# The high halves of q cast by ScalarE instead of VectorE for the first seven pairs

**Profiler page.** How to read it: one execution, slowest core, us unless ns; L and a number is a source line. 1 busy time by engine, 2 the same in 40 slices (tenths; PEclk the granted TensorE clock), 3 DMA queues, 4 the chain that set the end, 5 groups by cost and what they waited for, 6 DMA issues and landing times.

```text
span 497.0 us, 13852 instructions
## 1 busy us (share of the span) xinstructions
PE 459.7 (92%) x5504; PEld 394.9 (79%) x5504; DVE 344.4 (69%) x784; ACT 266.2 (54%) x586; POOL 307.8 (62%) x647
## 2 busy tenths in 40 slices
PE   2576788998999999999999999999999999999997
PEld 2565665787988898889988898889988898779887
DVE  5767877777578867787678867787678866753441
ACT  3446666655466635664466635764466635651340
POOL 1777675677567765777567755777567756741340
PEclk9869889999999999999999999999999999999999
DMA  6288876245455336434465437334464335310101
GB/s 205 84 147 134 130 120 150 56 86 87 87 128 84 66 66 116 75 69 86 87 128 86 68 68 116 75 63 86 87 129 65 65 56 88 65 30 1 44 0 44
DMA packets 117136, 42.58 MB, mean 86 GB/s; under 512 B 102992, under 2 KB 116304, under 8 KB 117072
## 3 DMA queue, kind: packets, MB, share of 16 engines
q1 hardware_dynamic: 112800, 37.50, 42.5%
q10 hardware_dynamic: 4272, 4.20, 2.7%
HBM read 12.32 MB, written 4.19 MB: 33 GB/s over the span
## 4 chain that ended last, share of the span: by engine, by line
PE 75%; POOL 6%; DVE 5%; DMA 4%; issue 4%; SPq 2%; ACT 2%; POOLq 0%; DVEq 0%; ACTq 0%
PE bank L402 22%; PE bank L404 19%; PE bank L403 19%; PE bank L474 5%; PE bank L459 4%; PE bank L484 2%; PE bank L492 2%; DMA kT<-kz 2%; SPq L331 1%; POOL nt L1153 1%; POOL nt L1155 1%; POOL nt L1151 1%; PE bank L413 1%; PE bank L416 1%; DMA stage<-w_qkv 1%
## 5 line engine op out<-in xcount | busy, mean ns | idle before, releaser
L1173 POOL TENSOR_TENSOR h_lo<-hb,h_hi 128x512 fp32r<-128x512 f32 x64 | 83.4, 1309 | 52.2 <-ACT h_hi L697 52.1
L402 PE MATMUL bank<-yT_hi,wup_hi 128*128 128x512 f32 x256 | 105.8, 413 | 0.5 <-DVE hb L938 0.4
L404 PE MATMUL bank<-yT_hi,wup_lo 128*128 128x512 f32 x256 | 101.1, 395 | 0.0
L403 PE MATMUL bank<-yT_lo,wup_hi 128*128 128x512 f32 x256 | 100.7, 393 | 0.0
L402 PE MATMUL bank<-wdn_hi,h_hi 128*128 128x256 f32 x256 | 74.3, 290 | 0.1
L637 ACT ACTIVATE p<-bank 128x512 f32<-128x512 f32 x128 | 69.2, 596 | 8.4 <-PE bank L459 8.3
L404 PE MATMUL bank<-wdn_hi,h_lo 128*128 128x256 f32 x256 | 71.9, 281 | 0.0
L403 PE MATMUL bank<-wdn_lo,h_hi 128*128 128x256 f32 x256 | 71.9, 281 | 0.0
L1164 POOL TENSOR_TENSOR kz<-qk,kz 128x256 f16<-128x256 f32 x58 | 43.4, 769 | 45.3 <-ACT kz L676 45.3
L697 ACT ACTIVATE h_hi<-hb 128x512 fp32r<-128x512 f32 x64 | 40.3, 629 | 57.9 <-DVE hb L943 56.7
L402 PE MATMUL bank<-wqkv_hi,tT_hi 128*128 128x256 f32 x192 | 60.2, 313 | 9.6 <-DVE tT_lo L839 5.6
(11 more groups left out here) (73 smaller groups left out, 938.7 us busy)
## 6 DMA issues: line engine op xcount, KB each, us to landing
xbuf<-x SPq DMA_DIRECT2D x32, 128.0 KB, 3.6
cbuf<-ctx_in SPq DMA_DIRECT2D x32, 128.0 KB, 3.0
out<-obuf ACTq DMA_DIRECT2D x7, 512.0 KB, 3.2
stage<-w_up SPq DMA_DIRECT2D x4, 512.0 KB, 4.1
stage<-w_down SPq DMA_DIRECT2D x2, 512.0 KB, 4.6
kT<-kz SPq DMA_TRANSPOSE x58, 4.4
stage<-w_qkv SPq DMA_DIRECT2D x2, 384.0 KB, 4.2
out<-obuf ACTq DMA_DIRECT2D x4, 128.0 KB, 1.7
```

What stands on the lines that cost most here:

```text
L402: mm(o, lh, rh, start=first, stop=False)
L403: mm(o, lh, rl, start=False, stop=False)
L404: return mm(o, ll, rh, start=False, stop=last)
L1173: g.tensor_tensor(h_lo[:, c, :], hb[:, c % 3, :], h_hi[:, c, :].bitcast(F32), ALU.subtract).then_inc(S["h_lo_done"], 1)
```

**Old kernel.**

| | before |
|---|---|
| median of 3 runs | 498.34 us (497.24 to 498.4) |
| profiled execution: time, span | 498.78 us, 497.0 us |
| TensorE busy | 459.7 us (92%) |
| VectorE busy | 344.4 us (69%) |
| ScalarE busy | 266.2 us (54%) |
| GpSimd busy | 307.8 us (62%) |
| TensorE busy in 48 to 60 us, in 96 to 108 us | 7.64 us, 11.99 us |

**Task.**

```python
# in attention: 32 heads of 8 features, 64 keys per sequence
q = x @ Wq.T ; k, v from context
q = _rmsnorm(q); k = _rmsnorm(k)
attn = jax.nn.softmax(einsum('bhnd,bhmd->bhnm', q, k) * scale, axis=-1)
out = einsum('bhnm,bhmd->bhnd', attn, v)
# the block
x = x + tanh(g_xattn[0]) * attention(_layernorm(x), ctx_2048, Wq, Wk, Wv)
x = x + tanh(g_ffn[0]) * ffn(_layernorm(x))      # down(silu(gate) * up), hidden 1024
```

**Patch.** In `fill`, `q_high` of pairs 0 to 6 goes from VectorE's list into ScalarE's, ahead of `k_high` of the same pair. It waits for the same semaphores and writes the same tile. `emit` keeps `q_high` on VectorE for the other pairs.

```diff
+        q32 = qk32[:, 0:DIM].rearrange("p (h d) -> p h d", d=HD).unsqueeze(2).broadcast_to([P, HEADS, 2, HD])
 # ScalarE
+            def q_high(s):
+
+                act.wait_ge(S["norm_done"], s.done())
+                wait(act, qT_done[(s.q - 1) % 2], landed(s.back(1), 16))
+                nc.scalar.activation(q4[:, :, 0:4:2, :], q32, ACT.Copy).then_inc(S["hi_q"], 1)
+
...
                 squares(at(1))
+                q_high(at(0))
                 k_high(at(0))
                 t_hi(at(2))
...
                 t_hi(at(3))
+                q_high(at(1))
                 k_high(at(1))
                 exps(at(0), 0)
...
                 squares(at(3))
+                q_high(at(2))
                 k_high(at(2))
                 take_oT(at(0))
                 take_v(at(2))
...
                 squares(at(4))
+                q_high(at(3))
                 k_high(at(3))
                 y_hi(at(0))
...
                 take_v(at(4))
+                q_high(at(4))
                 k_high(at(4))
...
                 take_v(at(5))
+                q_high(at(5))
                 k_high(at(5))
...
                 exps(at(5), 0)
+                q_high(at(6))
                 k_high(at(6))
 # VectorE
-                q_high(at(0))
                 q_low(at(0))
...
-                q_high(at(1))
                 q_low(at(1))
...
-                q_high(at(2))
                 residual(at(0))
                 q_low(at(2))
...
-                q_high(at(3))
                 normalize(at(1))
                 q_low(at(3))
...
-                q_high(at(4))
                 second_norm(at(1))
                 q_low(at(4))
...
-                q_high(at(5))
                 second_mean(at(3))
...
-                q_high(at(6))
                 q_low(at(6))
```

More of the change, by code:

```diff
@@ L869, in qk_norm @@
                                 rqk[:, :].unsqueeze(2).broadcast_to([P, 2 * HEADS, HD]), ALU.mult).then_inc(S["norm_done"], 1)
-            q32 = qk32[:, 0:DIM].rearrange("p (h d) -> p h d", d=HD).unsqueeze(2).broadcast_to([P, HEADS, 2, HD])
             def q_high(s):
```

**Predicted.** TensorE is busy nearly all the time from about 72 us, so only start-up delay counts: 3.0 us late less 1.2 us given back, some 1.8 us more, making 500.2 us, between 497.9 and 502.6 us.

**After the run.** The kernel now needs 0.59% more time.

The changed kernel takes 500.86 us (median of 6 runs, 500.39 to 502.04), the kernel before 498.19 us (6 runs). The ratio is 1.0059, with a 95% interval of 1.0046 to 1.0072: slower by 0.6%, some 2.7 us by the medians.

The account below looks back on a forecast made before the run.

Parts of the forecast that it names:

- The start-up sets the end: First seven pairs: the change acts only on this start-up, and whatever delays it shifts the end by about as much.
- The price of the cast: The cast leaves VectorE, where it took 444 ns, and costs ScalarE about 632 ns, like a same-shape SBUF copy.
- Pairs 0 and 1: Start-up: pair 0's cast delays VectorE's subtraction for pair 2 about 0.6 us; pair 1's moves its k copies another 0.6 us.
- Pair 2: On ScalarE its cast waits for pair 1's transposed q, landing about 40.7 us, so copies of k start 3.0 us late.
- Given back: VectorE no longer idles 0.75 us for q of pair 3 nor does that 0.43 us cast: about 1.2 us back.
- The other side: ScalarE's idle time hides the casts, pair 1's transpose lands in time, only VectorE's saved 1.2 us counts: 497.1 us.

**Why the prediction was right, and which terms were off.**

**Main cause.** The kernel got slower because ScalarE's list, which runs in a fixed order, got a 0.53 us piece of work in each of the first seven pairs, ahead of instructions on which the start-up hangs. Four runs show it. A copy of the same size that nothing reads, added to ScalarE with the casts left on VectorE, cost 0.39%. With the casts on ScalarE and a second tile that removes the wait for the transpose, the kernel took 0.44% more than the kernel before with the same second tile. With only the casts of pairs 0, 1, 5 and 6, which never waited for a DMA, on ScalarE it lost 0.35%. With each cast behind the high half of k, where ScalarE hardly waited for a DMA, it lost 0.38%. The whole change lost 0.59%.

**The verdict.** The forecast was 500.2 us, between 497.9 and 502.6 us, and most probably slower; measured are 500.86 us.

**The start-up sets the end.** The prediction let the change act on the first seven pairs only and shift the end by about as much. That is right: the delay stands at 2.65 us when pair 7 is normalized (99.10 us against 96.45 us), and the span is 2.4 us longer.

**The price of the cast.** Right. 632 ns were taken from a copy of the same shape; the trace has 628 ns, and back to back the next instruction starts 0.53 us after it. The Trainium skill, page "ScalarE: Activation LUTs", section "What ACT_TABLE_LOAD costs", gives an instruction with immediate scale and bias 186 ns and 0.833 ns per element, with 93 ns of overlap between neighbours; for 512 elements that makes an estimate of 613 ns and 520 ns, and the trace agrees within 3%.

**Pairs 0 and 1.** For each of the two casts 0.6 us of delay were forecast, and that is about right. Less the 0.39 us by which this execution was late before any changed instruction ran, VectorE's subtraction for the transposed input of pair 2 was 0.52 us late and the high half of k of pair 1 1.06 us. But half of the second delay did not arrive at the transposes: GpSimd's low half of k took 1.35 us and not 1.89 us.

**Pair 2, the term that was mis-sized.** The prediction had k of pair 2 3.0 us late: 1.2 us from pairs 0 and 1, 0.6 us by its own cast, and so 1.2 us by the wait for the transposed q of pair 1, with a landing near 40.7 us. The flight of 4.36 us in this was read from pair 3's transpose. Pair 1's was issued 0.94 us late and not 1.2 us and flew 3.86 us, the cast began at 40.05 us, and k was 2.20 us late, of which 0.39 us stem from the start of this execution. More than its size, its weight was wrong: the wait put on ScalarE without any cast cost 0.10% (interval -0.03% to 0.23%), about 0.5 us, though it moved k of pair 2 by 1.36 us. The wait is the smaller part, and by these runs not clear of noise.

**Given back: right in size, by luck.** 1.2 us were forecast, because VectorE would be rid of its wait of 0.75 us for the transposed q of pair 3 and of its cast of 0.43 us. From the normalization of pair 4 to VectorE's subtraction behind it the delay does fall from 2.77 us to 1.60 us. But with the copies that nothing reads added on ScalarE and all casts left on VectorE, it falls there from 2.97 us to 1.78 us, as much without any relief. The wait goes because the normalization comes late enough to find the transpose landed, and the instruction ahead of the subtraction took 0.41 us in both kernels and 0.88 us before. The missing cast itself gained nothing here: VectorE's subtraction had to wait for the one on ScalarE (0.27 us of idle time) and came 1.41 us after the normalization, against 1.39 us with the cast on VectorE.

**What the sum left out.** It had no term for pair 3, whose cast and wait add 0.67 us at the high half of k, and it stopped at pair 4. The casts of pairs 5 and 6 come after the give-back and cost again, 0.52 and 0.55 us: with pair 6's, ScalarE's exponentials are 2.32 us late and the high half of k behind the cast 2.83 us, and the split of the down weights right behind it as much. So an oversized wait and three casts without a term nearly cancelled, and it is luck that the total came within 0.7 us.

**The other side did not come.** That ScalarE, busy 54%, would hide the casts in its idle time was the strongest case for a faster kernel. Its idle time lies for the most part ahead of the inputs of each pair, and the casts come when the inputs are there: ahead of the casts of pairs 0 and 5 ScalarE waits 1.65 and 1.47 us for the normalization, and the next instruction stands right behind each. The Trainium skill, page "Perfetto Trace Analysis", section "Optimizing Scalar/DVE Operations", says that offloading work to ScalarE may make sense where VectorE is saturated. VectorE, busy 69% over the span, was not, and the relief of 2.8 us of busy time bought nothing that the runs show; they agree with the condition.

**What stays open.** How the loss divides over the single pairs. Putting the cast behind the high half of k still lost 0.38%, so the path through k alone is not the explanation; the intervals don't tell its share. Nor is it known whether part of the loss lies ahead of the first cast. Each kernel has one trace, and in the eight traces the normalization of pair 0 starts between 20.69 us (the kernel before) and 21.83 us (with the unread copies added), ahead of everything that was changed; chance from execution to execution and an effect of the kernel can't be told apart by these. From there to the normalization of pair 7 the delay still grows by 2.26 us in the changed kernel and by 1.68 us with the unread copies.

**What to carry to other kernels.**

Before work goes from a fuller engine to an emptier one, read what stands right behind the new place in the receiving engine's list: in a stretch where several engines hand one item on, each instruction there can delay the chain by its own length, whatever the busy shares are. A wait that shows up large in a trace may cost little, since a later stage can give it back; price it by adding the wait alone and the work alone. A gain that a trace seems to show should be looked for in a control without its supposed cause. A tile that makes a writer wait should be doubled on both sides of a comparison, or its gain is taken for that of the change.

**What else the runs showed.**

A second tile for the split q, without any other change, made the kernel before faster by 0.22% (497.82 us against 498.61 us in the same set of runs). And the start is not the same in all executions: the products of pair 1 followed one another at 0.12 us in the profile before and at 0.21 us in the profile after, where they begin at 16.61 us in place of 16.59 us. The granted clock on record does not show why: it is 1.00 of full speed in both from 16.6 to 20.6 us. ScalarE then waited 2.80 us for them and not 1.55 us, and the normalization of pair 0 came 0.39 us later, ahead of the first instruction that the change touches.
